# Token statistics spread through DRAM, feature-major normalisation and token-major values in a fused attention and gated MLP layer

### What does this kernel compute?

```python
xn = (x - mean) / sqrt(var + 1e-5)             # per token, over the 128 features
v = xn @ Wv * (1.0 - DECAY)                    # DECAY = 0.99
k = sigmoid(xn @ Wk + bk)
q = sigmoid(xn @ Wq + bq)
# by blocks of 128 tokens; decays[i, j] = DECAY ** (i - j) for j <= i, else 0
a = einsum('bntd,bnsd->bnts', q, k) * decays
y = einsum('bnts,bnsv->bntv', a, v)
kv_blk = einsum('bntd,bntv->bndv', k, v * decays[T_BLK - 1, :, None])
kv2 = concatenate([zeros, kv_blk[:, :-1]], axis=1)
kv = einsum('nm,bmdv->bndv', block_decays, kv2)
y2 = einsum('bntd,bndv->bntv', q, kv) * decays[:, :1]
attn = (y + y2).reshape(B, T, Dv) @ Wo
gate, up = xn @ wg.T, xn @ wu.T                # integer weights / 127, hidden size 384
out = x + attn + (silu(gate) * up) @ wd.T
```

### Which lines change?

- Two `row_stat` rows per token (minus the mean, and the reciprocal deviation) are stored to a DRAM tensor, and read back into every partition (`spread_stat`), for the sequences from 2 on. GpSimd then normalises the feature-major x in two 128x512 operations and makes the low part; the four normalised blocks and their transposes are left out. Sequences 0 and 1 go on as before.
- The statistics are taken three sequences ahead, in another place of VectorE's order; those of 2 and 3 both fall into sequence 0.
- The projection by `wvo` moves ahead of the attention: `values` multiplies each token block by `wvo`, with 256-column matmuls against the high and low parts side by side and 128-column ones for the low part of x. ScalarE copies one half out, VectorE adds the other (`value_sum`), and the attention and state products over `v_tok` are summed straight into `ps_o`. `ps_z`, its copies, and `project` are gone.
- The decay of q moves from GpSimd to VectorE and reads PSUM; the sigmoid of q is written in place.

```diff
-        minus_mean = sb2("minus_mean", [P, NB])
-        var_eps = sb2("var_eps", [P, NB])
-        rstd = sb2("rstd", [P, NB])
+        mean_var = [sb(f"mean_var{b}", [P, NB, 2]) for b in range(B)]
+        var_eps = [sb(f"var_eps{b}", [P, NB]) for b in range(B)]
+
+        row_stat = [sb(f"row_stat{b}", [P, 2, NB]) for b in range(B)]
+        row_store = nc.dram_tensor("row_store", (B, 2, T), F32)
+        spread_stat = sb2("spread_stat", [P, 2, T])
+        centred = sb("centred", [P, T])
+        xs = sb("xs", [P, T])
         xn = sb2("xn", [P, NB, P])
...
-        z_hi = sb("z_hi", [P, T], F32R)
-        z_lo = sb("z_lo", [P, T], F32R)
-        z_last = sb("z_last", [P, T])
...
+        ps_v = psum("ps_v")
         ps_o = psum("ps_o")
         gate_bank = [ps_g, ps_q, ps_g]
         up_bank = [ps_u, ps_k, ps_u]
         out_bank = [ps_o, ps_k]
+
+        value_banks = [[ps_v, ps_o if b == 0 else ps_t] for b in range(B)]
         OUT_PARTS = [slice(0, T - P), slice(T - P, T)]
...
+        def of_pair(bank, m):
+            return bank[:].rearrange("p (n m e) -> p n m e", m=2, e=P)[:, :, m]
...
+            def store_rows(b):
+                sp.wait_ge(rstd_ready, b + 1)
+                sp.dma_start(row_store[b].rearrange("j (p n) -> p j n", n=NB), row_stat[b][:]).then_inc(row_stored[b], 16)
+
+            def spread_rows(b):
+                sp.wait_ge(row_stored[b], 16)
+                if b >= 4:
+                    sp.wait_ge(xs_ready, b - 3)
+                sp.dma_start(spread_stat[b % 2][:].rearrange("p j t -> p (j t)"),
+                             row_store[b].rearrange("j t -> (j t)").partition_broadcast(P)).then_inc(spread_ready[b], 16)
+
             load_token_major(1)
             sp.wait_ge(xt_loaded[1], 16)
             load_token_major(2)
+            load_feature_major(2)
+            sp.wait_ge(xt_loaded[2], 16)
+            load_token_major(3)
             load_feature_major(0)
-            for b in range(B):
+            store_rows(2)
+            spread_rows(2)
+            load_feature_major(3)
+            load_feature_major(1)
+            store_rows(3)
+            spread_rows(3)
+            load_token_major(4)
+            for b in range(1, B):
+                sp.wait_ge(y_ready, b)
+                sp.dma_start(out[b - 1], y_out[(b - 1) % 2][:]).then_inc(y_stored[(b - 1) % 2], 16)
                 if b + 3 < B:
-                    sp.wait_ge(xf_loaded[b], 16)
-                    load_token_major(b + 3)
-                if b + 1 < B:
-                    load_feature_major(b + 1)
-                    sp.wait_ge(y_ready, b + 1)
-                    sp.dma_start(out[b], y_out[b % 2][:]).then_inc(y_stored[b % 2], 16)
+                    store_rows(b + 3)
+                    spread_rows(b + 3)
+                    load_feature_major(b + 3)
+                if b + 4 < B:
+                    load_token_major(b + 4)
             last = (B - 1) % 2
...
             def rsqrt_var(b):
-                p = b % 2
                 pool.wait_ge(mean_var_ready, b + 1)
-                nc.gpsimd.tensor_tensor(var_eps[p][:], mean_var[p][:, :, 1], eps[:], ALU.add).then_inc(var_eps_ready, 1)
+                nc.gpsimd.tensor_tensor(var_eps[b][:], mean_var[b][:, :, 1], eps[:], ALU.add).then_inc(var_eps_ready, 1)
                 if b >= 1:
-                    nc.gpsimd.tensor_scalar(minus_mean[p][:], mean_var[p][:, :, 0], -1.0, 0.0, ALU.mult, ALU.add)
+                    nc.gpsimd.tensor_scalar(row_stat[b][:, 0], mean_var[b][:, :, 0], -1.0, 0.0, ALU.mult, ALU.add)
                 pool.wait_ge(var_eps_ready, b + 1)
-                nc.gpsimd.tensor_tensor(rstd[p][:], var_eps[p][:], minus_half[:], ALU.pow).then_inc(rstd_ready, 1)
-
-            def norm_apply(b):
-                p = b % 2
-                pool.wait_ge(xt_loaded[b], 16)
-                pool.wait_ge(rstd_ready, b + 1)
-                if b >= 2:
-                    pool.wait_ge(z_psum_ready, b - 1)
+                nc.gpsimd.tensor_tensor(row_stat[b][:, 1], var_eps[b][:], minus_half[:], ALU.pow).then_inc(rstd_ready, 1)
+
+            def norm_second():
+                pool.wait_ge(xt_loaded[1], 16)
+                pool.wait_ge(rstd_ready, 2)
                 for n in range(NB):
-                    nc.gpsimd.tensor_scalar(xn[p][:, n], xt[b][:, n], minus_mean[p][:, n:n + 1], rstd[p][:, n:n + 1],
-                                            ALU.add, ALU.mult).then_inc(xn_ready[b], 1)
+                    nc.gpsimd.tensor_scalar(xn[1][:, n], xt[1][:, n], row_stat[1][:, 0, n:n + 1], row_stat[1][:, 1, n:n + 1],
+                                            ALU.add, ALU.mult).then_inc(xn_ready[1], 1)
+
+            def norm_feature_major(b):
+                pool.wait_ge(xf_loaded[b], 16)
+                pool.wait_ge(spread_ready[b], 16)
+                nc.gpsimd.tensor_tensor(centred[:], xf[b][:], spread_stat[b % 2][:, 0], ALU.add).then_inc(centred_ready, 1)
+                pool.wait_ge(centred_ready, b - 1)
+                if b >= 3:
+                    pool.wait_ge(xT_hi_ready, b)
+                nc.gpsimd.tensor_tensor(xs[:], centred[:], spread_stat[b % 2][:, 1], ALU.mult).then_inc(xs_ready, 1)
+
+            def subtract_xT(b):
+                pool.wait_ge(xT_hi_ready, b + 1)
+                nc.gpsimd.tensor_tensor(xT_lo[b % 2][:], xs[:], xT_hi[b % 2][:].bitcast(F32),
+                                        ALU.subtract).then_inc(xT_lo_ready, 1)
 
             def low_h(b, c):
                 pool.wait_ge(h_hi_ready, b * NH + c + 1)
                 nc.gpsimd.tensor_tensor(h_lo[:, c], h[:, c], h_hi[:, c].bitcast(F32),
                                         ALU.subtract).then_inc(h_lo_ready[c], 1)
-
-            def decayed_q(b):
-                pool.wait_ge(q_sig_ready, b + 1)
-                nc.gpsimd.tensor_tensor(qT[b % 2][:].rearrange("p (n t) -> p n t", n=NB),
-                                        q_sig[b % 2][:].rearrange("p (n t) -> p n t", n=NB),
-                                        rise, ALU.mult).then_inc(q_ready, 1)
 
...
+            rsqrt_var(1)
+            norm_second()
+            low_h(0, 0)
+            rsqrt_var(2)
+            low_h(0, 1)
+            low_h(0, 2)
+            rsqrt_var(3)
+            for b in range(1, B):
                 if b + 1 < B:
-                    rsqrt_var(b + 1)
-                    norm_apply(b + 1)
+                    norm_feature_major(b + 1)
                 low_h(b, 0)
+                if b + 1 < B:
+                    subtract_xT(b + 1)
+                if b + 3 < B:
+                    rsqrt_var(b + 3)
                 low_h(b, 1)
                 if b < B - 1:
                     low_h(b, 2)
-                    decayed_q(b + 1)
...
             def copy_xT(b):
-                act.wait_ge(xT_psum_ready, b + 1)
-                nc.scalar.copy(xT_hi[b % 2][:], ps_t[:]).then_inc(xT_hi_ready, 1)
+                if b < 2:
+                    act.wait_ge(xT_psum_ready, b + 1)
+                else:
+                    act.wait_ge(xs_ready, b - 1)
+                nc.scalar.copy(xT_hi[b % 2][:], ps_t[:] if b < 2 else xs[:]).then_inc(xT_hi_ready, 1)
 
             def sigmoid_q(b):
                 act.wait_ge(q_psum_ready, b + 1)
-                nc.scalar.activation(q_sig[b % 2][:], ps_q[:], ACT.Sigmoid, bias=bq_c).then_inc(q_sig_ready, 1)
+                nc.scalar.activation(ps_q[:], ps_q[:], ACT.Sigmoid, bias=bq_c).then_inc(q_sig_ready, 1)
...
-            def high_z(b):
-                act.wait_ge(z_psum_ready, b + 1)
-                if b < B - 1:
-                    nc.scalar.copy(z_hi[:], ps_z[:]).then_inc(z_hi_ready, 1)
-                else:
-                    nc.scalar.copy(z_last[:], ps_z[:]).then_inc(z_last_ready, 1)
+            def low_values(b):
+                act.wait_ge(v_psum_ready, b + 1)
+                for i, bank in enumerate(value_banks[b]):
+                    nc.scalar.copy(v_low[:, BLOCKS[i]], of_pair(bank, 1)).then_inc(v_low_ready, 1)
...
             for b in range(B):
                 sigmoid_gate(b, 0)
                 sigmoid_gate(b, 1)
+                if b == 0:
+                    low_values(0)
                 token_keys(b)
                 round_h(b, 0)
                 sigmoid_gate(b, 2)
...
                 if b + 1 < B:
                     sigmoid_q(b + 1)
                     sigmoid_k(b + 1)
-                high_z(b)
+                    low_values(b + 1)
...
-            def norm_apply(b):
-                p = b % 2
-                dve.wait_ge(mean_var_ready, b + 1)
-                dve.wait_ge(rstd_ready, b + 1)
+            def norm_first():
+                dve.wait_ge(mean_var_ready, 1)
+                dve.wait_ge(rstd_ready, 1)
                 for n in range(NB):
-                    nc.vector.tensor_scalar(xn[p][:, n], xt[b][:, n], mean_var[p][:, n, 0:1], rstd[p][:, n:n + 1],
-                                            ALU.subtract, ALU.mult).then_inc(xn_ready[b], 1)
```

(192 more changed lines are left out.)

2 lines of the change are left out of this document (removed).

### Where does the old version spend its time?

How to read it: one execution, slowest core, us unless ns; L and a number is a source line. 1 busy time by engine, 2 the same in 40 slices (tenths; PEclk the granted TensorE clock), 3 DMA queues, 4 the chain that set the end, 5 groups by cost and what they waited for, 6 DMA issues and landing times.

```text
span 94.2 us, 1565 instructions
## 1 busy us (share of the span) xinstructions
PE 87.9 (93%) x527; PEld 75.7 (80%) x527; DVE 70.1 (74%) x173; ACT 58.6 (62%) x107; POOL 65.1 (69%) x93
## 2 busy tenths in 40 slices
PE   3958799999999999999999999999999999999980
PEld 3936588888998789888988899878988898888950
DVE  0678899949895889768994989588976895398830
ACT  2467987673768386846767376838684676737420
POOL 3044999899659965997589965996599758705500
PEclk9999999999999999999999999999999999999998
DMA  2975450000720036001800082004200150002003
GB/s 66 308 267 128 130 188 0 7 0 0 259 78 0 0 135 203 7 0 61 277 0 0 0 243 91 7 0 132 90 0 0 58 164 3 7 0 111 0 7 111
DMA packets 4617, 7.39 MB, mean 78 GB/s; under 512 B 512, under 2 KB 1792, under 8 KB 4608
## 3 DMA queue, kind: packets, MB, share of 16 engines
q1 hardware_dynamic: 3888, 6.69, 21.9%
q10 hardware_dynamic: 720, 0.59, 1.9%
HBM read 5.18 MB, written 2.10 MB: 77 GB/s over the span
## 4 chain that ended last, share of the span: by engine, by line
PE 85%; DVE 4%; DMA 4%; issue 1%; SPq 1%; DVEq 0%
PE ps_z L580 8%; PE ps_a L568 8%; PE ps_a L577 6%; PE ps_o L515 6%; PE ps_o L518 6%; PE ps_z L595 6%; DMA ffn_int<-in_ffn_w 4%; PE ps_g L515 4%; PE ps_u L518 4%; PE ps_g L518 4%; PE ps_u L515 4%; PE ps_t L486 3%; PE ps_t L564 3%; PE ps_k L518 2%; PE ps_k L515 2%; PE ps_q L515 2%
## 5 line engine op out<-in xcount | busy, mean ns | idle before, releaser
L241 POOL TENSOR_TENSOR h_lo<-h,h_hi 128x512 fp32r<-128x512 f32 x23 | 29.6, 1288 | 16.2 <-ACT h_hi L295 16.2
L295 ACT CAST h_hi<-h 128x512 fp32r<-128x512 f32 x24 | 14.8, 617 | 5.5 <-DVE h L395 5.5
L236 POOL TENSOR_SCALAR xn<-xt,minus_mean,rstd 128x128 f32<-128x128 f32 x28 | 12.2, 453 | 1.2 <-issue 1.0
L291 ACT ACTIVATE sig_g<-ps_g 128x512 f32<-128x512 f32 x16 | 9.6, 600 | 4.8 <-PE ps_g L518 4.8
L389 DVE SCALAR_TENSOR_TENSOR silu_g<-ps_g,sig_g 128x512 f32<-128x512 f32 x16 | 11.0, 687 | 2.0 <-ACT sig_g L291 2.0
L291 ACT ACTIVATE sig_g<-ps_q 128x512 f32<-128x512 f32 x8 | 4.8, 598 | 10.8 <-PE ps_q L518 10.8
L413 DVE TENSOR_TENSOR z_lo<-ps_z,z_hi 128x512 fp32r<-128x512 f32 x7 | 4.8, 691 | 8.9 <-ACT z_hi L309 8.9
L395 DVE SCALAR_TENSOR_TENSOR h<-ps_u,silu_g 128x512 f32<-128x512 f32 x16 | 11.0, 686 | 0.3
L515 PE MATMUL ps_o<-h_lo,ffn_hi 128*128 128x512 f32 (+1 forms) x24 | 10.7, 447 | 0.0
L518 PE MATMUL ps_o<-h_hi,ffn_hi 128*128 128x512 f32 (+1 forms) x24 | 9.3, 388 | 0.0
L366 DVE BATCH_NORM_STATS2 stats<-xt 128x6 f32<-128x128 f32 x32 | 6.9, 277 | 3.1 <-DMA xt<-in_x_tok 3.1
(11 more groups left out here) (107 smaller groups left out, 212.8 us busy)
## 6 DMA issues: line engine op xcount, KB each, us to landing
xf<-in_x_feat SPq DMA_DIRECT2D x8, 256.0 KB, 2.9
xt<-in_x_tok SPq DMA_DIRECT2D x7, 256.0 KB, 2.7
out_y<-y_out SPq DMA_DIRECT2D x7, 256.0 KB, 2.0
ffn_int<-in_ffn_w SPq DMA_DIRECT2D x3, 192.0 KB, 4.1
out_y<-y_out SPq DMA_DIRECT2D x1, 192.0 KB, 1.9
qk_f<-in_qk_w ACTq DMA_DIRECT2D x1, 129.0 KB, 3.2
decay_c<-in_decay ACTq DMA_DIRECT2D x1, 128.5 KB, 4.3
xt<-in_x_tok SPq DMA_DIRECT2D x1, 128.0 KB, 2.4
```

The lines of the kernel that those rows point to most:

```text
L236: nc.gpsimd.tensor_scalar(xn[p][:, n], xt[b][:, n], minus_mean[p][:, n:n + 1], rstd[p][:, n:n + 1], ALU.add, ALU.mult).then_inc(xn_ready[b ...
L241: nc.gpsimd.tensor_tensor(h_lo[:, c], h[:, c], h_hi[:, c].bitcast(F32), ALU.subtract).then_inc(h_lo_ready[c], 1)
L291: nc.scalar.activation(sig_g[:, c], gate_bank[c][:], ACT.Sigmoid, scale=SCALE).then_inc(sig_g_ready, 1)
L295: nc.scalar.copy(h_hi[:, c], h[:, c]).then_inc(h_hi_ready, 1)
```

### How long did it take before?

| | |
|---|---|
| measured time, median of 3 | 96.65 us (96.43 to 96.89) |
| profiled execution | 95.98 us, of which the span is 94.2 us |
| TensorE matmuls busy | 87.9 us (93%) |
| VectorE busy | 70.1 us (74%) |
| GpSimd busy | 65.1 us (69%) |
| ScalarE busy | 58.6 us (62%) |
| share of TensorE in the chain that ended last | 85% |
| granted TensorE clock, mean | 0.996 of full speed |
| from one `ps_g` product of hidden chunk 2 to the next sequence's | 44.36 to 54.57, 10.21 us |
| busy in the stretch 38 to 49 us | TensorE 11.00, VectorE 8.98, GpSimd 8.79, ScalarE 7.33 of 11.00 us |
| statistics and aggregates of one sequence on VectorE | 48.35 to 49.63, 1.28 us |

### What was predicted before the run?

The prediction took the VectorE-ScalarE loop to bound the four sequences with statistics, keeping most of TensorE's gain from arriving. Its terms, 0.4 - 0.5 - 0.3 + 1.5 - 0.6 = +0.5 us, gave near 97.1; it predicted 97.0 us, range 95.0 to 99.0.

### Did it help?

The kernel now needs 7.0% more time.

| | before | after |
|---|---|---|
| measured time, median | 96.61 us (96.43 to 96.89) | 103.53 us (102.45 to 103.92) |
| ratio, 95% interval | | 1.070 (1.0635 to 1.0764) |
| span of the profiled execution | 94.2 us | 101.7 us |

The change makes the kernel 6.9 us slower.

What follows compares the result with a forecast made beforehand.

Steps and rivals of the forecast that it cites:

- TensorE alone: TensorE's work in seven sequences: a gain of 0.33 us each, 2.3 us in all, most of it not expected to arrive.
- 0.5 us arrive in two sequences together: The two sequences after the four that carry statistics: a gain of 0.5 us.
- 0.70 us of projection and 0.43 us of transposes: Work taken off TensorE per sequence: three 512-column projections, 0.70 us, and four transposes, 0.43 us.
- The value matmuls: Eight matmuls added to TensorE: four short ones at 0.35 us, four of 256 columns at 0.45 us, 0.8 us together.
- The loop of VectorE and ScalarE: In the four sequences that carry statistics, this loop takes 10.3 us: plus 0.4 us in the sum.
- Sequence 0, plus 1.5 us for statistics and value sums on VectorE: First sequence: VectorE does 1.28 us of statistics and 0.85 us of value sums before the mask, statistics again later: plus 1.5 us.
- The last sequence: The last sequence gains 0.3 us, and 0.6 us goes of VectorE's 1.52 us wait for the projection at the end.

### Why was the prediction wrong?

The forecast was 97.0 us with a range of 95.0 to 99.0; the kernel takes 103.5 us. The direction was right, for reasons that mostly were not.

**The main cause was left out: a load held behind a dependent round trip on one queue.** The sum had no term for SyncE's order. In the changed kernel SyncE stores the rows of a sequence, waits for the store to land, issues the spread, and only then issues the token-major load that the next statistics need; those statistics are needed for the next rows. From one sequence's statistics to the next a turn of that circle takes 10.41, 10.08 and 11.69 us, and sequences 2 to 4 take 10.42, 10.17 and 11.60 us; VectorE, which works in order, stops at the statistics in each of them. The greatest loss, 4.1 us in sequence 1, is the first pass: there the store of 4 KB took 4.47 us behind a spread and two loads issued just ahead of it, the load 4.83 us, and VectorE stood still for 4.68 us. In sequence 4 it stood still for 1.93 us. With nothing changed but these loads issued ahead of the store, the kernel took 97.87 us in place of 103.53: 5.7 of the 6.9 us. (The two profiled executions differ by 5.9 us; 0.7 of them lie ahead of the first sequence and are not explained by the loads.) The Trainium skill, in DMA: Bandwidth & Descriptors, section "Anatomy of one DMA — SWDGE (gpsimd) path", says that DMA engines do not wait on semaphores and that such a wait happens on the issuing sequencer before dispatch; the trace agrees, with the load issued at 27.92 us, 0.37 us behind the spread (27.55), which in turn follows the landing of the store. Its section "Rules for kernel authors" has the remedy, to issue a DMA early and wait on its semaphore late; moving the loads ahead did that here.

**The bytes make it worse, but are not the cause.** The change raises the traffic from 7.4 to 10.6 MB, and loads land after 4.7 us in place of 2.7. With spreads of an eighth of the size and the order kept the kernel still took 101.45 us, so some 2 us of the loss go with the bytes, roughly measured. With all the bytes and the loads issued early they landed after 3.2 us, so most of the lateness came with the place in the order. With five of the six spreads and the held loads added to the kernel before, it took 96.47 us (ratio 0.995), no more than before.

**TensorE alone was to gain 0.33 us a sequence, of which the forecast let 0.5 us arrive in two sequences together; it gains 0.03 in each.** The work taken off it was put rightly: 0.70 us of projection and 0.43 us of transposes. The value matmuls were put at 0.8 us and measure 0.88. The missing term is what the removed work had hidden: without the transposes TensorE reaches the products that wait for VectorE's mask of the attention too early. It stands idle for 0.11 us (the mask ends at 84.18, the products start at 84.28), and since the weights are loaded only then, these products take 0.74 us in place of 0.67; the state products take 0.64 in place of 0.58 us. That is 1.13 removed, 0.88 added and 0.24 in new joints. The run with the new attention alone splits it: 10.43 us a sequence against 10.20 before, and 10.17 with the normalisation by features as well. The two halves of the change cancel: the attention costs 0.23 us, and of the 0.43 us of transposes 0.26 are won.

**The loop of VectorE and ScalarE, put at 10.3 us in sequences that carry statistics: not seen.** With the loads issued early, sequences with statistics are 10.17 to 10.18 us long, those without 10.17 to 10.20. What VectorE holds TensorE up by is the 0.11 us at the mask, with statistics or without. The forecast took a loop estimated from durations to differ from the period by 0.1 us; its estimates were not that good.

**Sequence 0, plus 1.5 us for statistics and value sums on VectorE: right in kind, wrong in cause and size.** It measures plus 2.66 us, and plus 2.42 with early loads. But with the statistics in their old places and only the attention new it is already plus 2.07 us: sequence 0 carries the value matmuls of two sequences, 1.76 us of TensorE's time, while its own projection would have fallen into sequence 1. Some 0.5 us of this is only where the count begins: before, TensorE waited 0.50 us for the low part of `wvo` ahead of sequence 0, and with the new attention alone sequence 0 begins at 10.10 in place of 10.62 us. The statistics and the rest of the normalisation by features account for about 0.35 us. The first spread, which GpSimd awaits for 2.70 us, adds most of another 0.9 us in sequence 1; the prediction had no term for that either.

**The last sequence: right in kind, too small.** The prediction expected 0.3 us and 0.6 us less; it is 1.3 us shorter (13.20 to 11.86), as neither the projection of sequence 6 nor the last one is left in it.

With the order of the loads mended, what remains is +2.4 and +0.9 us in the first two sequences, −1.4 us in the last and nearly nothing between: 97.9 us, which is inside the range that was given. The range failed by the one term that was left out. That the rest comes to within a microsecond of the forecast is in part luck: the first two sequences lose more than was summed, and the last wins more.

### What carries over to other kernels?

Before costing the engines, write down the order of each issuing queue and mark its waits: an independent load behind a wait for a store inherits everything that the store waits for. If the load then feeds that same chain, one turn of the circle is a floor for the period, as in sequences 2 and 4 here. When work is taken off the busiest engine, ask what it had hidden; here four transposes had covered a wait for the mask, and 0.17 of their 0.43 us was not there to be won. Work moved ahead by one stage is paid for twice in the first stage and is missing from the last, so the ends are to be summed apart from the middle.

### What did the runs show of the hardware?

- A store of 4 KB took between 1.6 and 4.5 us until it had landed: 4.3 us behind two loads of 256 KB and a small spread, 1.56 us with the engines idle. What else is in flight is not all of it: at 55.98 us in the changed kernel the store took 3.24 us with no other transfer in flight, and the same store took 2.6 to 3.0 us in the three runs that issue the loads early, narrow the spreads, or both. The Trainium skill, in DMA: Bandwidth & Descriptors, section "Anatomy of one DMA — SWDGE (gpsimd) path", puts the fixed part of one DMA on GpSimd's path at about 2.0 us. The stores here are issued by SyncE, so this is not the same path; the least of them lies below that figure, at 1.56 us, and the most at over twice it.
- A spread of 64 KB in 128 pieces of 512 bytes landed after a median of 3.7 us, one of 512 KB in pieces of 4 KB after 4.3 us; with the loads issued early the two medians are 3.4 and 4.4 us. An eighth of the bytes saved 0.6 to 1.0 us.
- In the run with narrow spreads TensorE's granted clock stood at 0.50 (1.2 GHz) from 34 to 36 us and at 0.66 from 36 to 38, after a wait of TensorE of 1.86 us that ended at 33.47; from the first gate product to the third it took 4.25 us there in place of 3.47. In the profiled execution of the change a longer wait, 2.40 us, left the clock at 1.00.

```profile
34.00:36.00 2.00, 1.86 (x5) 1.35 (x5) 1.35 (x3) 1.58 (x4) 2.00 (x3) 0.50 0.09 6
36.00:38.00 2.00, 2.00 (x7) 1.54 (x6) 0.72 (x2) 0.60 (x1) 1.92 (x2) 0.66 0.22 50
```

The columns are the stretch, its length, the busy times of TensorE, its weight loads, VectorE, ScalarE and GpSimd, the granted clock, the DMA share and GB/s.
